# A transformer layer with a dense mixture of experts on 8 cores: the weights of the experts read in f32 where they are used, in place of a staging pass to bf16 in HBM

### What is the reference?

```python
xn = _layernorm(x)
# attention
qkv = jnp.einsum('bsh,oh->bso', xn, w_qkv) + b_qkv
q, k, v = jnp.split(qkv, 3, axis=-1)
probs = jax.nn.softmax(jnp.einsum('bqh,bkh->bqk', q, k) / scaling, axis=-1)
attn = jnp.einsum('bso,po->bsp', jnp.einsum('bqk,bkh->bqh', probs, v), w_out) + b_out
# experts: w_gate, w_up [8, 2048, 1024], w_down [8, 1024, 2048], all f32
h = _rmsnorm(xn, rms_weight)
w_dense = top-2 of softmax(h @ router_w), renormalised, else 0
g = jnp.einsum('td,edf->tef', h, w_gate)
u = jnp.einsum('td,edf->tef', h, w_up)
eo = jnp.einsum('tef,efd->ted', silu(g) * u, w_down)
moe = jnp.einsum('te,ted->td', w_dense, eo)
sh = silu(h @ sw_gate) * (h @ sw_up) @ sw_down
return x + attn + moe + sh
```

### What does the change do?

The staging pass and its three bf16 tensors go. The weight slices of the experts are loaded from the f32 inputs by DMAs of GpSimd's queue that cast as they load, with no wait for a staging semaphore. The 16 casts of the attention weights are issued one after each piece of an expert, beginning with the first expert. The down product has three `jbuf` buffers in place of two, `silu_b` and `tmul_b` two in place of three, and the transposing of w_qkv goes in thirds in place of halves.

```diff
@@ -130,9 +130,6 @@
         kd = dict(kind="ExternalOutput") if self.dbg else {}
         self.d_xn = nc.dram_tensor("xn_d", [T, D], BF16, **kd).ap()
         self.d_wqkv_bf = nc.dram_tensor("wqkv_bf", [FQKV, D], BF16, **kd).ap()
-        self.d_wg_bf = nc.dram_tensor("wg_bf", [NE + 1, D, FF], BF16).ap()
-        self.d_wu_bf = nc.dram_tensor("wu_bf", [NE + 1, D, FF], BF16).ap()
-        self.d_wd_bf = nc.dram_tensor("wd_bf", [NE + 1, FF, D], BF16).ap()
         self.d_wqkvT = nc.dram_tensor("wqkvT", [D, FQKV], BF16, **kd).ap()
         self.d_wout_bf = nc.dram_tensor("wout_bf", [D, D], BF16).ap()
         self.d_woutT = nc.dram_tensor("woutT", [D, D], BF16).ap()
@@ -168,23 +165,6 @@
     def bank(self, which, i):
         t = self.psA if which == "A" else self.psB
         return t[:, i * 512:(i + 1) * 512]
-
-    def stage_moe(self):
-        slabs = self.staging_cast_slabs()
-        self.stgm_done_e = {}
-        for e in range(NE + 1):
-            for (dst, src) in ((self.d_wg_bf, self.i_wg), (self.d_wu_bf, self.i_wu)):
-                sfrom = src[e, :, :] if e < NE else (self.i_swg if dst is self.d_wg_bf else self.i_swu)
-                self.dma("gpsimd", f"g_stgm{e}", dst[e, :, :], sfrom)
-            sfrom = self.i_wd[e, :, :] if e < NE else self.i_swd
-            self.dma("gpsimd", f"g_stgm{e}", self.d_wd_bf[e, :, :], sfrom)
-            self.stgm_done_e[e] = self.cnt[f"g_stgm{e}"]
-            if e >= 2:
-                for _ in range(3):
-                    if slabs:
-                        slabs.pop(0)()
-        while slabs:
-            slabs.pop(0)()
 
     def p0_ln(self, ctx):
         nc, NT, T = self.nc, self.NT, self.T
@@ -394,37 +374,40 @@
         wub = [sb(f"wub{i}", [128, ND * 128], BF16) for i in range(2)]
         wdb = [sb(f"wdb{i}", [128, NFC * 1024], BF16) for i in range(2)]
         a_s = sb("a_s", [128, NFC * T], BF16)
-        silu_b = [sb(f"silu{i}", [128, 512], BF16) for i in range(3)]
-        tmul_b = [sb(f"tmul{i}", [128, 512], BF16) for i in range(3)]
-        jbuf = [sb(f"jbuf{i}", [128, 2048], F32) for i in range(2)]
+        silu_b = [sb(f"silu{i}", [128, 512], BF16) for i in range(2)]
+        tmul_b = [sb(f"tmul{i}", [128, 512], BF16) for i in range(2)]
+        jbuf = [sb(f"jbuf{i}", [128, 2048], F32) for i in range(3)]
 
         wg_t = {}; wu_t = {}; wd_t = {}
         def prefetch_gu(e, fc, parity, after_te=0):
             self.wait("gpsimd", "te", after_te)
-            self.wait("gpsimd", f"g_stgm{e}", self.stgm_done_e[e])
+            src_g = self.i_wg[e, :, :] if e < NE else self.i_swg
+            src_u = self.i_wu[e, :, :] if e < NE else self.i_swu
             wg_t[(e, fc)] = self.dma(
-                "gpsimd", f"c_wg{parity}",
+                "gpsimd", f"g_wg{parity}",
                 wgb[parity][:, :].rearrange("p (dc f) -> p dc f", dc=ND),
-                self.d_wg_bf[e, :, fc * 128:(fc + 1) * 128]
-                .rearrange("(dc p) f -> p dc f", p=128))
+                src_g[:, fc * 128:(fc + 1) * 128].rearrange("(dc p) f -> p dc f", p=128))
             wu_t[(e, fc)] = self.dma(
-                "gpsimd", f"c_wu{parity}",
+                "gpsimd", f"g_wu{parity}",
                 wub[parity][:, :].rearrange("p (dc f) -> p dc f", dc=ND),
-                self.d_wu_bf[e, :, fc * 128:(fc + 1) * 128]
-                .rearrange("(dc p) f -> p dc f", p=128))
+                src_u[:, fc * 128:(fc + 1) * 128].rearrange("(dc p) f -> p dc f", p=128))
 
         def prefetch_wd(e, half, parity, after_te=0):
             self.wait("gpsimd", "te", after_te)
-            self.wait("gpsimd", f"g_stgm{e}", self.stgm_done_e[e])
+            src = self.i_wd[e, :, :] if e < NE else self.i_swd
             wd_t[(e, half)] = self.dma(
-                "gpsimd", f"c_wd{parity}",
+                "gpsimd", f"g_wd{parity}",
                 wdb[parity][:, :].rearrange("p (fc d) -> p fc d", fc=NFC),
-                self.d_wd_bf[e, :, half * 1024:(half + 1) * 1024]
-                .rearrange("(fc p) d -> p fc d", p=128))
+                src[:, half * 1024:(half + 1) * 1024].rearrange("(fc p) d -> p fc d", p=128))
 
         prefetch_gu(0, 0, 0)
         prefetch_gu(0, 1, 1)
         prefetch_wd(0, 0, 0)
+        slabs = self.staging_cast_slabs()
+        def bg_slab(n=1):
+            for _ in range(n):
+                if slabs:
+                    slabs.pop(0)()
 
         self.wait("tensor", "ve", self.wd_ready)
         gu_mm_done = {}
@@ -469,8 +452,8 @@
                     w, b0 = pairs[slot]
                     pg = self.bank(w, b0)
                     pu = self.bank(w, b0 + 1)
-                    self.wait("tensor", f"c_wg{par}", wg_t[(e, fc)])
-                    self.wait("tensor", f"c_wu{par}", wu_t[(e, fc)])
+                    self.wait("tensor", f"g_wg{par}", wg_t[(e, fc)])
+                    self.wait("tensor", f"g_wu{par}", wu_t[(e, fc)])
                     if wb_ready and fc == 0 and tt == 0:
                         self.wait("tensor", "ve", wb_ready)
                     self.wait("tensor", "ve", h_free.get(slot, 0))
@@ -522,6 +505,7 @@
                     prefetch_gu(e, fc + 2, par, after_te=gu_mm_done[(e, fc)])
                 elif e < NE:
                     prefetch_gu(e + 1, fc + 2 - NFC, par, after_te=gu_mm_done[(e, fc)])
+                bg_slab(1 if e == 0 else 1)
 
             for half in range(2):
                 parj = half
@@ -531,10 +515,10 @@
                     prefetch_wd(e + 1, 0, 0, after_te=wd_mm_done.get((e, 0), 0))
                 if half == 1 and e + 1 < NE:
                     wb_build(e + 1, h_free=h_free)
-                self.wait("tensor", f"c_wd{parj}", wd_t[(e, half)])
+                self.wait("tensor", f"g_wd{parj}", wd_t[(e, half)])
                 self.wait("tensor", "ve", a_done_v)
                 for tc in range(NT):
-                    slotj = (tc // 2) % 2
+                    slotj = (tc // 2) % 3
                     sub = tc % 2
                     for dt in range(2):
                         jb = (tc * 2 + dt) % 4 if self.J_BANKS == 4 else 2 + dt
@@ -566,6 +550,7 @@
                                        half * 1024:(half + 1) * 1024]
                             .rearrange("(two p) d -> p two d", p=128),
                             jbuf[slotj][:, :].rearrange("p (two d) -> p two d", two=2), **kw)
+        bg_slab(len(slabs))
         self.moe_last_h = gu_mm_done[(NE, NFC - 1)]
         self.moe_acc_t = {k: self.cnt.get(k, 0) for k in ("g_acc0", "g_acc1")}
 
@@ -583,13 +568,13 @@
 
     def stage_weights(self, ctx):
         nc = self.nc
-        HB = FQKV // 2
+        HB = FQKV // 3
         bounce = ctx.enter_context(nc.sbuf_tensor("stg", [128, HB], BF16))
         cast_done = self.cnt.get("g_stgc", 0)
         self.wait("sync", "g_stgc", cast_done)
         prev = 0
         for dc in range(ND):
-            for fh in range(2):
+            for fh in range(3):
                 self.wait("sync", "s_stgw", prev)
                 t = self.dmat("s_stgt", bounce[:, :],
                               self.d_wqkv_bf[fh * HB:(fh + 1) * HB, dc * 128:(dc + 1) * 128])
@@ -902,7 +887,6 @@
             self.ctx = ctx
             self.declare()
             self.alloc_persist(ctx)
-            self.stage_moe()
             with ExitStack() as chm:
                 self.ht = chm.enter_context(nc.sbuf_tensor("ht", [128, ND * self.T], BF16))
                 with ExitStack() as cwb:
```

### What did one profiled run look like?

One profiled execution on the slowest core, in us unless ns is written; L12 is line 12 of the kernel. 1 busy time (PEld: TensorE's weight loads), 2 busy tenths in 40 slices (PEclk: granted clock), 3 DMA queues, 4 the chain that ended last, 5 costly groups with the idle time before them and its releaser, 6 DMA issues.

```text
span 6288.5 us, 57133 instructions; the slowest of 8 cores (6202.3 to 6288.5 us)
## 1 busy us (share of the span) xinstructions
PE 4572.5 (73%) x20817; PEld 2016.5 (32%) x20817; DVE 1222.5 (19%) x2033; ACT 251.1 (4%) x404; POOL 387.5 (6%) x380
## 2 busy tenths in 40 slices
PE   0000000005999999999989999999957999999999
PEld 0000000002444444444434444444423444434433
DVE  2020100103131312222131212222111111112123
ACT  0000000000000000000000000000000000001000
POOL 1000000000000101011010101011000000000000
PEclk9999955556999999999999999999978999999999
DMA  9999999997784625446181625436296211132456
GB/s 131 121 125 121 125 119 127 118 109 189 178 226 91 126 54 102 74 73 109 34 141 41 121 54 97 84 74 108 48 108 87 68 36 57 61 112 91 116 166 220
DMA packets 444882, 666.60 MB, mean 106 GB/s; under 512 B 314104, under 2 KB 346904, under 8 KB 436032
## 3 DMA queue, kind: packets, MB, share of 16 engines
q0 software_dynamic: 81248, 428.02, 43.8%
q1 hardware_dynamic: 321888, 151.03, 11.8%
q10 hardware_dynamic: 41472, 83.90, 4.0%
HBM read 516.14 MB, written 390.07 MB: 144 GB/s over the span
## 4 chain that ended last, share of the span: by engine, by line
PE 64%; another core or an unknown queue 20%; DMA 9%; DVE 4%; issue 1%; DVEq 0%; ACTq 0%; ACT 0%; PEldq 0%; SPq 0%; POOLq 0%; PEld 0%
PE psA L482 16%; PE psA L490 16%; PE psB L547 10%; DMA moe_d<-jbuf 8%; PE psA L636 7%; PE psB L867 4%; PE psA L674 4%; PE psA L798 3%; PE psA L730 2%; PE psB L730 2%; DVE jbuf L557 1%; PE psA L639 1%; DVE mean L246 1%; PE psA L448 0%
## 5 line engine op out<-in xcount | busy, mean ns | idle before, releaser
L547 PE MATMUL psB<-wdb,a_s 128*128 128x512 bf16 x4608 | 1059.1, 393 | 180.8 <-DVEq L85 180.7
L482 PE MATMUL psA<-ht,wgb 128*128 128x512 bf16 x4608 | 1044.1, 380 | 1.0 <-DVEq L85 1.0
L490 PE MATMUL psA<-ht,wub 128*128 128x512 bf16 x4608 | 1041.5, 379 | 0.0
L300 PE MATMUL psA<-identb_s,xn2ch 128*128 128x128 bf16 x256 | 29.7, 305 | 1091.9 <-DVEq L85 1091.9
L547 PEld LDWEIGHTS psB<-wdb,a_s 128*128 128x128 bf16 x4608 | 460.2, 101 | 783.2 <-issue 285.9
L482 PEld LDWEIGHTS psA<-ht,wgb 128*128 128x128 bf16 x4608 | 451.5, 98 | 548.0 <-issue 6.0
L490 PEld LDWEIGHTS psA<-ht,wub 128*128 128x128 bf16 x4608 | 450.9, 98 | 543.7
L557 DVE COPY jbuf<-psB 128x512 f32<-128x512 f32 x576 | 398.3, 692 | 844.8 <-DMA moe_d<-jbuf 525.5
L636 PE MATMUL psA<-ht,wqp 128*128 128x512 bf16 x2048 | 465.6, 380 | 17.0 <-DMA bqh<-b_qkv 17.0
L506 DVE TENSOR_TENSOR tmul<-psA,wb 128x512 bf16<-128x512 f32 x256 | 177.2, 692 | 1444.3 <-PE psA L490 1444.3
L300 PEld LDWEIGHTS psA<-identb_s,xn2ch 128*128 128x128 bf16 x256 | 25.1, 140 | 1096.4 <-issue 1096.4
(11 more groups left out here) (94 smaller groups left out, 1449.2 us busy)
## 6 DMA issues: line engine op xcount, KB each, us to landing
moe_d<-jbuf POOLq DMA_DIRECT2D x144, 1024.0 KB, 10.3
wgb<-wg_bf POOLq DMA_DIRECT2D x72, 512.0 KB, 6.2
wub<-wu_bf POOLq DMA_DIRECT2D x72, 512.0 KB, 7.0
wdb<-wd_bf POOLq DMA_DIRECT2D x18, 2048.0 KB, 17.4
wg_bf<-w_gate POOLq DMA_DIRECT2D x8, 4096.0 KB, 554.3
wu_bf<-w_up POOLq DMA_DIRECT2D x8, 4096.0 KB, 594.7
wd_bf<-w_down POOLq DMA_DIRECT2D x8, 4096.0 KB, 634.2
wqkv_bf<-w_qkv POOLq DMA_DIRECT2D x12, 2048.0 KB, 673.6
```

The costliest lines, as they stand in the source:

```text
L482: last = en.matmul(pg[:, :], wgb[par][:, dc * 128:(dc + 1) * 128], self.ht[:, dc * T + tt * 512: dc * T + (tt + 1) * 512], start=(dc == 0) ...
L490: last = en.matmul(pu[:, :], wub[par][:, dc * 128:(dc + 1) * 128], self.ht[:, dc * T + tt * 512: dc * T + (tt + 1) * 512], start=(dc == 0) ...
L547: last = en.matmul(pj[:, :], a_s[:, fc * T + tc * 128: fc * T + (tc + 1) * 128], wdb[parj][:, fc * 1024 + dt * 512: fc * 1024 + (dt + 1) * ...
```

### How fast was the old version?

| what | before |
|---|---|
| timed runs | 6726.88 and 7039.57 us |
| the profiled execution | 6290.05 us |
| its span, slowest core (7) | 6288.5 us; the eight cores 6202.3 to 6288.5 us |
| TensorE busy | 4572.5 us (73%), 20817 matmuls |
| VectorE busy | 1222.5 us (19%) |
| mean granted clock of TensorE, core 7 | 0.923 (cores 0.869 to 0.983) |
| DMA moved by core 7 | 666.60 MB, mean 106 GB/s |
| first and last gate matmul start | 1510.6 us, 4546.5 us |
| first matmul of the projections | 4786.4 us |

### Did it help?

Change in run time: -15.9%.

The changed kernel took 5406.5 us, the median of 11 runs (5270.12 to 6029.29), against 6407.28 us for 10 runs of the kernel before (6265.16 to 7039.57). The ratio is 0.8412 with a 95% interval of 0.8381 to 0.8444: faster by 16%. The profiled execution took 5297.28 us, its slowest core, core 0, 5295.7 us.

What follows compares the result with a forecast made beforehand. DMA engines casting weights were taken to bound the first 1,420 us; 1,120 us saved, 80 us lost to attention casts and 80 us regained gave about 5,160 us, raised by part of the timed-run excess to 5,500 us, range 5,080 to 5,850.

Steps and rivals of the forecast that it cites:

- the main mechanism: Front: weight casts keep the DMA engines full for 1,420 us; removing the expert casts takes some 1,120 us off.
- The layernorm: Front, four waves: each 33 us of arithmetic plus four 10.3 us loads of x, about 75 us; 300 us in all.
- The expert slices: Expert stage: two 512 KB slices with a cast, each twice 6.2 us, take 25 us, under a step's 28 us.
- The attention casts: First two experts: 2 MB casts of 17 us each add up to 14 us of wait in 16 steps, perhaps 80 us.
- The third output buffer: Down product: takes back at most the 181 us TensorE lost ahead of the down matmuls, perhaps 80 us.
- Sum and carry-over: Whole kernel: 1,130 us off the profiled 6,290 gives 5,160; part of the timed runs' 437 and 750 us excess added.
- The way to the other side: Expert stage: casting 512-byte rows lengthens each of 72 steps by over 16 us; 1,440 us, time 7,150; chance 0.02.

### Why was the prediction right, and where it was not?

The time, 5406.5 us, was forecast as 5,500 us in a range of 5,080 to 5,850 us, and the main mechanism was right; that the number came so near is in part luck, as the last point below says. **The main cause is that the casts of the expert weights no longer stand in front of everything else.** Before, they kept the DMA share at 1.00, and the first gate matmul ran at 1,513 us; after, it runs at 280 us. With the 33.6 MB of attention casts put back in front alone, the experts started 283 us later, 119 GB/s; the 147 MB of the whole pass (27 casts of 4.2 MB and 16 of 2.1 MB) took 1,233 us, 119 GB/s too. With the whole traffic of before, but each expert's weights cast during the expert before it and the attention weights first, and with three output buffers, the shortest run took 5,551 us against 6,286 us: 736 us gained without removing a byte. Where the barrier merely stopped waiting for the casts, the start moved by 11 us, since the router's weights then waited behind the casts in the same queue.

The loads of x show the mechanism: issued on SyncE's queue, 1 MB took 226.1 us (median) beside the casts of GpSimd's queue and 10.2 us without them. The chain of the kernel before, in the second wave of the layernorm, shows the waits for three such loads, and behind each the reduction (`mean`) that reads it:

```profile
131.71 187.29 another core or an unknown queue
319.11 2.29 DVE mean L246
321.71 38.12 another core or an unknown queue
359.93 2.29 DVE mean L246
362.53 33.67 another core or an unknown queue
396.30 2.29 DVE mean L246
```

The loads were issued within 5 us, from 124.8 us on, and landed 36 to 41 us apart, about as far apart as the 4 MB casts of the pass landed (37 to 42 us). The Trainium skill, "DMA: Bandwidth & Descriptors", section "Issuing engines are not separate DMA queues", says that DMAs from the scalar, sync and gpsimd engines run on the same 16 DMA engines and interleave. The traces agree, with the 226.1 and 10.2 us above. The same page of the Trainium skill, section "SWDGE vs HWDGE vs iDMA", says that only one queue is allocated for the DMAs that GpSimd starts. The kernel before with the barrier's wait for the casts left out agrees: its router weights were issued at 1285.8 us and released the first router matmul at 1422.7 us, behind the casts.

Point by point:

- **The layernorm, 75 us a wave and about 300 us: mis-sized.** A wave took 42 us (51.2 to 93.5 us), and the last one ended near 183 us. I had put 33 us of arithmetic and 41 us of loading end to end. In the trace the loads of a wave overlap each other and the arithmetic, and the chain holds only 10.4 to 13.6 us of them. The front gained 1,233 us, not 1,120.
- **The expert slices, read as f32 with a cast, fit under the 28 us that a step of 128 matmuls takes: right.** They landed in 7.7 and 10.3 us, less than the 12.4 us each that I took as twice the time before. The nine gate and up phases took 2,010 us against 2,008.
- **The attention casts would cost up to 14 us in each of 16 gate and up steps, perhaps 80 us: this step failed.** These steps did not wait: the two phases that hold them took 225 and 223 us, as before, with the DMA share at 0.84 in the second. The casts pushed the transposes of the attention weights from 1,416 to 1,950 us, mostly beside expert 0, whose results are plain writes, to 889 to 2,015 us, where the down phases of experts 1 to 3 accumulate into HBM. Those three phases grew by 170 us together, from about 125 us to 202, 161 and 185. With the transposes held back until expert 3 was done, they fell to 159, 139 and 135 us, and experts 4 and 5 rose from 129 and 124 to 171 and 173: the cost travels with the transposes. By the 91 us that appeared there and the 115 us that left experts 1 to 3 it is about half or more of the 182 us given back. Of the rest, about 55 us in experts 1 to 3, some 18 us of waiting were seen behind the last attention cast in expert 1; the remainder is not settled. The change also cut the transposes of w_qkv into more pieces (64 transposes in all in place of 48), and what that alone does was not tried.
- **The third output buffer takes back perhaps 80 us of what the kernel before lost: the size is right, the gain is not there.** With two buffers the shortest run took 84 us more (5353.87 against 5270.12 us), with an interval that reaches down to nearly nothing; the down phases of experts 5 to 7 took 144 to 145 us instead of 123 to 126 (125 to 137 on cores 0 to 3, the ones to be compared). But against the kernel before, at 126 us with two buffers, there is no gain: with f32 weights read in the down phase it took about 18 us more with two buffers, and 8 us more with three, where bf16 copies gave 116 us. That a half of the down weights then lands after 32.0 us instead of 17.4 is the likely reason, and was not tried by itself.
- **Sum and carry-over: errors that cancelled in part, which is luck.** The sum for the profiled execution was 5,160 us (its terms, 1,120 less 80 plus 80, give 5,170); it took 5,297 us. The front gave 112 us more, and the expert stage gave back 182 us by the medians, and 235 us on core 0, the slowest, where the sum had nothing. To this sum I added about 340 us, since the two timed runs of before had lain above their profile. That step failed: the runs of the changed kernel that the ratio counts took 5270 to 5301 us, as the profile did, and only the median over all runs, 5406.5 us, came near the forecast.
- **The way to the other side, slices so slow that the time is 7,150 us: did not happen, and the figure does not follow.** 72 steps of 20 us on top of the forecast are 6,940 us. The slices landed well within their step.

### What carries over to other kernels?

Bulk work that nobody needs yet does not run for free because its queue is another one: look at the DMA share of the stretch and ask what stands behind it. Moving such work to where the share is low (0.20 in the gate and up phase of expert 2 of the kernel before) gave most of what removing it gave: 736 us, against 995 us between the shortest runs of before and after (6265.16 and 5270.12 us). Then follow what was released: work that was timed by the removed wait moves too, and costs only where it meets a phase that waits for DMAs, so a transfer is best placed beside the matmuls that don't.

### What was not expected of the hardware?

- Near 1, the share of the DMA engines no longer tells how long a down phase takes: 116, 121, 143 and 183 us were seen at shares of 1.00 (bf16 copies), 1.10 (attention casts first), 1.01 (two output buffers) and 1.14 (beside the transposes), with 172 GB/s moved in the shortest and 133 in the longest.
- The transposes of the attention weights with their stores, the same bytes, took 535 us in the kernel before (48 of them, 1416 to 1950 us on core 7) and 1,126 us after (64 of them, 889 to 2014 us on core 3). Held back behind expert 3, the 64 took about 1,000 us. They slow down too, and not only what they disturb; how much of it is the number of pieces is open.
- Eight cores with the same program and data sizes drifted apart: on core 7 the down phases of experts 4 to 7 took 112 to 119 us, on core 0 140 to 145 us, in one execution. Why was not tried.
